# Self attention: k summed and cast on GpSimd in position 2, second half of the q projection and the turn of q one position later

## The diff under test

In steps 2 to 7, GpSimd sums the turned k and casts it into its stack in position 2; before, the sum of k was part of GpSimd's sum over 640 columns in position 4, and the cast was ScalarE's, in position 6. The second half of the q projection goes from position 2 to 3, VectorE's turn of q from 3 to 4, GpSimd's sum of q (now 512 columns) from 4 to 5, its cast of q from 5 to 6, and from step 3 on the low part of the next x from 5 to 3. Steps 0 and 1 do the same work in the same positions as before.

```diff
@@ -233,7 +233,7 @@
     s_hi3, s_q3lo, s_k3lo = sem("a_stack_hi"), sem("a_q3_lo"), sem("a_k3")
     s_t3, s_q3T, s_k3T = sem("a_stacks_transposed"), sem("a_q3T"), sem("a_k3T")
     s_s, s_mn, s_sub, s_p = sem("a_scores"), sem("a_min"), sem("a_minus_min"), sem("a_probs")
-    s_khi = sem("a_k3_hi")
+    s_khi, s_kadd = sem("a_k3_hi"), sem("a_k_rotated")
     s_pt, s_ptc, s_pv = sem("a_probs_transposed"), sem("a_prT"), sem("a_pv")
     s_sum, s_rs, s_rs16 = sem("a_sums"), sem("a_recip_sums"), sem("a_recip_wide")
     s_R, s_Rc = sem("a_recip_spread"), sem("a_recip_copied")
@@ -256,6 +256,12 @@
     def x_raw(b):
 
         return on[:].rearrange("p (c t) -> p c t", c=KC) if b == 1 else xT_raw[:]
+
+    def k_high():
+
+        return (k3[:].rearrange("p g two s -> p g (two s)").rearrange("p g (r s) -> p g r s", r=4)
+                [:, :, :, 0:DH1].bitcast(F32R),
+                rot[:, D:D + KV1].rearrange("p (g one d) -> p g one d", one=1, d=DH1).broadcast_to([P, G1, 4, DH1]))
 
     def normalised(b):
 
@@ -336,13 +342,19 @@
                                       .broadcast_to([P, R1, G1, DH1])).then_inc(s_rs16, 1)
             if j == 1 and live(t - 4) and t >= B + 2:
                 inverse_roots(t - 4)
-            if j == (3 if t == 1 else 4) and live(t):
+            if j == 2 and 2 <= t < B:
+                pool.wait_ge(s_k0, t + 3)
+                pool.wait_ge(s_k3lo, t)
+                nc.gpsimd.tensor_tensor(rot[:, D:D + KV1], rot_a[:, D:D + KV1], rot_b[:, D:D + KV1], ALU.add)\
+                    .then_inc(s_kadd, 1)
+                pool.wait_ge(s_kadd, t - 1)
+                pool.wait_ge(s_t3, 6 * t - 4)
+                nc.gpsimd.tensor_copy(*k_high()).then_inc(s_khi, 1)
+            if j == ((4, 3)[t] if t < 2 else 5) and live(t):
                 pool.wait_ge(s_rq, t + 1)
-                at_least(pool, s_k3lo, t)
                 at_least(pool, s_q3lo, t)
-                cs = slice(0, D if t < 2 else D + KV1)
-                nc.gpsimd.tensor_tensor(rot[:, cs], rot_a[:, cs], rot_b[:, cs], ALU.add).then_inc(s_rot, 1)
-            if j == 5 and live(t):
+                nc.gpsimd.tensor_tensor(rot[:, 0:D], rot_a[:, 0:D], rot_b[:, 0:D], ALU.add).then_inc(s_rot, 1)
+            if j == (5 if t < 2 else 6) and live(t):
                 pool.wait_ge(s_rot, t + 1)
                 at_least(pool, s_t3, 6 * t)
                 nc.gpsimd.tensor_copy(q3[:, :, 0:2 * DH1].bitcast(F32R).rearrange("p h (two d) -> p h two d", two=2),
@@ -353,7 +365,7 @@
                 nc.gpsimd.tensor_tensor(q3[:, :, 2 * DH1:3 * DH1],
                                         rot[:, 0:D].rearrange("p (h d) -> p h d", d=DH1),
                                         q3[:, :, 0:DH1], ALU.subtract).then_inc(s_q3lo, 1)
-            if j == (3, 1, 1)[t] if t < 3 else j == 5 and live(t + 1):
+            if j == (3, 1, 1)[t] if t < 3 else j == 3 and live(t + 1):
                 xT_lo(t + 1)
             if j == 3 and t == 2:
                 pool.wait_ge(s_o1_in, 16)
@@ -436,16 +448,10 @@
                 act.wait_ge(s_on, b + 1)
                 at_least(act, s_wout, b)
                 nc.scalar.copy(onT[0][:], normalised(b)[:].rearrange("p (c t) -> p c t", c=KC)).then_inc(s_onhi, 1)
-            if j == (4, 3)[t] if t < 2 else j == 6 and live(t):
-                if t < 2:
-                    act.wait_ge(s_k0, 2 * t + 2)
-                else:
-                    act.wait_ge(s_rot, t + 1)
+            if t < 2 and j == (4, 3)[t]:
+                act.wait_ge(s_k0, 2 * t + 2)
                 at_least(act, s_t3, 6 * t - 4)
-                nc.scalar.copy(k3[:].rearrange("p g two s -> p g (two s)").rearrange("p g (r s) -> p g r s", r=4)
-                               [:, :, :, 0:DH1].bitcast(F32R),
-                               rot[:, D:D + KV1].rearrange("p (g one d) -> p g one d", one=1, d=DH1)
-                               .broadcast_to([P, G1, 4, DH1])).then_inc(s_khi, 1)
+                nc.scalar.copy(*k_high()).then_inc(s_khi, 1)
 
         return step
 
@@ -502,10 +508,9 @@
                 nc.vector.reciprocal(rs, sums1[b % 2].rearrange("p g r -> p r g")).then_inc(s_rs, 1)
             if j == 1 and live(t):
                 dve.wait_ge(s_kv, t + 1)
-                at_least(dve, s_rot, t)
-                turned = turn(KVB, D, KV1, 2)
+                at_least(dve, s_kadd, t - 2)
+                turn(KVB, D, KV1, 2).then_inc(s_k0, 1)
                 if t < 2:
-                    turned.then_inc(s_k0, 1)
                     dve.wait_ge(s_k0, 2 * t + 1)
                     nc.vector.tensor_tensor(rot[:, D:D + KV1], rot_a[:, D:D + KV1], rot_b[:, D:D + KV1], ALU.add)\
                         .then_inc(s_k0, 1)
@@ -523,8 +528,9 @@
                 nc.vector.tensor_tensor(xnT[1][:, :, b * T:(b + 1) * T],
                                         KVB[:].rearrange("p (c t) -> p c t", c=KC),
                                         f32(xnT[0][:, :, b * T:(b + 1) * T]), ALU.subtract).then_inc(s_xnlo, 1)
-            if j == 3 and live(t):
+            if j == (3 if t < 2 else 4) and live(t):
                 dve.wait_ge(s_q, t + 1)
+                at_least(dve, s_rot, t)
                 turn(QB, 0, D, 0).then_inc(s_rq, 1)
             if j == 7 and t == 1:
                 dve.wait_ge(s_const, 32)
@@ -717,7 +723,7 @@
                 at_least(pe, s_y, t - 3)
                 at_least(pe, s_rq, t)
                 x_times(t, QB[:, 0:D // 2], wq, 0, D // 2)
-            if j == (0 if t == 1 else 2) and 0 < t < B:
+            if j == (0 if t == 1 else 3) and 0 < t < B:
                 x_times(t, QB[:, D // 2:D], wq, D // 2, D // 2).then_inc(s_q, 1)
             if j == 0 and t == 1:
                 pe.wait_ge(s_ident, 16)
```

## The computation

```python
q = (x @ Wq.T).reshape(b, t, H, DH).transpose(0, 2, 1, 3)
k = (x @ Wk.T).reshape(b, t, HKV, DH).transpose(0, 2, 1, 3)
v = (x @ Wv.T).reshape(b, t, HKV, DH).transpose(0, 2, 1, 3)
q = q * cos + _rotate_half(q) * sin
k = k * cos + _rotate_half(k) * sin
scores = jnp.einsum('bhgtd,bhkd->bhgtk', qg, k) / math.sqrt(DH)
attn = softmax(where(causal, scores, finfo.min))
out = einsum('bhgtk,bhkd->bhgtd', attn, v)...reshape(b, t, E) @ Wo.T
x = _layernorm(x + out)
```

## Where the time went without the edit

| what | value |
|---|---|
| median of three runs | 1063.23 us |
| lowest, highest | 1060.95, 1064.43 us |
| the profiled execution's own time | 1062.28 us |
| its span | 1060.3 us |
| TensorE clock granted over the span | 0.998 of full |
| TensorE busy | 1024.6 us, 97% |
| VectorE busy | 747.2 us, 70% |
| ScalarE busy | 503.7 us, 48% |
| GpSimd busy | 462.7 us, 44% |

### Its profile

How to read it: one execution, slowest core, us unless ns; L and a number is a source line. 1 busy time by engine, 2 the same in 40 slices (tenths; PEclk the granted TensorE clock), 3 DMA queues, 4 the chain that set the end, 5 groups by cost and what they waited for, 6 DMA issues and landing times.

```text
span 1060.3 us, 20511 instructions
## 1 busy us (share of the span) xinstructions
PE 1024.6 (97%) x6354; PEld 890.0 (84%) x6354; DVE 747.2 (70%) x2237; ACT 503.7 (48%) x1377; POOL 462.7 (44%) x560
## 2 busy tenths in 40 slices
PE   7899979999989999999999999999999999999998
PEld 6678857888878888888888888888888888888886
DVE  5789888654657576776767676767676767676884
ACT  5899987454424344434343444444343434343422
POOL 8676565699934243332424242424242424242052
PEclk9999999999999999999999999999999999999999
DMA  4301002225273637473646464656465554636102
GB/s 155 130 22 51 2 1 71 98 107 210 82 261 134 238 126 245 144 251 128 235 144 223 166 228 147 224 168 222 140 221 165 196 193 168 225 117 212 58 1 80
DMA packets 44844, 158.72 MB, mean 150 GB/s; under 512 B 4736, under 2 KB 21504, under 8 KB 32128
## 3 DMA queue, kind: packets, MB, share of 16 engines
q0 software_dynamic: 14240, 103.82, 28.4%
q1 hardware_dynamic: 30560, 54.37, 15.3%
HBM read 148.73 MB, written 9.44 MB: 149 GB/s over the span
## 4 chain that ended last, share of the span: by engine, by line
PE 83%; issue 4%; DVE 4%; ACT 3%; POOL 3%; DMA 1%; POOLq 0%; ACTq 0%; DVEq 0%
PE bank L1948 25%; PE bank L758 22%; PE bank L2110 16%; PE bank L2097 5%; PE bank L2080 5%; PE bank L2128 3%; PE bank L2087 2%; ACT pr L410 1%; PE bank L684 1%; PE bank L571 1%; POOL sm L326 1%; DVE sm L483 1%; DMA ring<-block_sums 1%; PE bank L2166 1%; PE bank L665 1%
## 5 line engine op out<-in xcount | busy, mean ns | idle before, releaser
L1339 ACT ACTIVATE pr<-sm,nmx 128x128 f32<-128x128 f32 x256 | 99.9, 391 | 168.9 <-DVE nmx L1595 168.5
L1046 POOL TENSOR_TENSOR bm<-mask,bias 128x512 f32<-128x512 f32 x64 | 84.9, 1327 | 162.1 <-DVE nmx L1595 158.5
L1645 DVE TENSOR_TENSOR acc<-acc,bank 128x512 f32<-128x512 f32 x128 | 86.2, 685 | 78.9 <-PE bank L2110 78.9
L1075 POOL TENSOR_TENSOR pool_gate<-eps 128x1 f32<-128x1 f32 x95 | 37.7, 397 | 235.9 <-PE bank L1948 235.9
L1948 PE MATMUL bank<-ring,wqk_hi 128*128 128x512 f32 x392 | 111.6, 406 | 4.9 <-DMA ring<-block_sums 2.2
L1613 DVE TENSOR_TENSOR wqk_lo<-qk_raw,wqk_hi 128x512 fp32r<-128x512 f32 x98 | 105.6, 1078 | 9.5 <-ACT wqk_hi L1369 9.5
L1332 ACT COPY v<-bank 128x256 f32<-128x256 f32 x124 | 45.9, 370 | 125.8 <-PE bank L758 78.7
L2110 PE MATMUL bank<-wo_hi,at_hi 128*128 128x512 f32 x256 | 100.7, 394 | 1.0 <-DVE acc L1645 1.0
L2110 PE MATMUL bank<-wo_lo,at_hi 128*128 128x512 f32 x256 | 100.1, 391 | 0.0
L2110 PE MATMUL bank<-wo_hi,at_lo 128*128 128x512 f32 x256 | 99.9, 390 | 0.0
L758 PE MATMUL bank<-wv_hi,cT_hi 128*128 128x256 f32 x512 | 88.4, 295 | 0.2 <-DVE wv_lo L1903 0.2
(11 more groups left out here) (295 smaller groups left out, 2587.7 us busy)
## 6 DMA issues: line engine op xcount, KB each, us to landing
ring<-block_sums POOLq DMA_DIRECT2D x96, 1024.0 KB, 5.2
qk_raw<-in_wqk SPq DMA_DIRECT2D x56, 256.0 KB, 5.3
o_raw<-in_wo SPq DMA_DIRECT2D x16, 512.0 KB, 3.4
v_raw<-in_wv SPq DMA_DIRECT2D x15, 512.0 KB, 4.6
block_sums<-stage SPq DMA_DIRECT2D x6, 512.0 KB, 4.2
acc<-in_x POOLq DMA_DIRECT2D x1, 2048.0 KB, 8.3
qk_raw<-in_wqk SPq DMA_DIRECT2D x4, 512.0 KB, 5.7
bias<-in_bias SPq DMA_DIRECT2D x16, 128.0 KB, 2.0
```

The costliest lines, as they stand in the source:

```text
L1046: nc.gpsimd.tensor_tensor(bm[:, s % 2], mask[:, HALF * (s // HG):HALF * (s // HG + 1), :], bias[:, i:i + 1, :].broadcast_to([P, HALF, T]), ...
L1339: e = nc.scalar.activation(pr[:, s % 2, k], sm[:, s % 2, k], ACT.Exp, bias=nmx[:, s % 2, k:k + 1], accum_out=sums[:, s % 2, k:k + 1])
L1645: nc.vector.tensor_tensor(acc[:, b], acc[:, b], PX[b % 2][:], ALU.add).then_inc(s_acc, 1)
```

## On the chip

About level: a run takes 0.42% more time than it did.

The change makes the kernel slower. The medians over the pooled runs (16 of each) are 1068.50 us with the change (1065.34 to 1070.87) against 1064.11 us before (1060.95 to 1067.31): a ratio of 1.0042, 95% interval 1.0031 to 1.0052, so 4.4 us by the medians. The forecast was 1062.0 us, from 1057.5 to 1066.0 us. The profiled execution after the change took 1065.34 us.

What follows compares the result with a forecast made beforehand. A chain through all engines, now with GpSimd in it, was taken to set the end. About 0.2 us a step, 1.2 us in six steps, took 1063.2 to 1062.0 us, range 1057.5 to 1066.0 us.

Steps and rivals of the forecast that it cites:

- TensorE idles only about 1 us a step: In steps 2 to 7 at most about 1 us of TensorE idle time each, some 6 us, can be won.
- VectorE starts position 3 about 1 us earlier: VectorE, idle 1.19 us before position 3's scores, can start them about 1 us earlier with the q half behind.
- GpSimd's list between the subtractions of positions 2 and 4: GpSimd's work from position 2's subtraction to position 4's ends near 113.25 instead of 113.45 us, about 0.2 us a step.
- the turn of q only keeps what lies behind it from speeding up: VectorE's turn of q delays position 5's minimum and the attention output's low part: nothing behind speeds up, gain 0.2 us.
- The way to the other side: Position 4's turn of q (1.4 us) delays minima and output product: 0.6 us a step lost, 1066.8 us; slower 0.25.

## Review

### Why the prediction was wrong

**The main cause.** The change is 4.4 us slower (1.0042, interval 1.0031 to 1.0052) because it makes each middle step of the self attention 0.74 us longer (20.15 to 20.89 us). What does it is the q part: the moves of the second half of the q projection, of VectorE's turn of q, and of GpSimd's sum and cast of q and low part of the next x. In each step a closed chain goes through TensorE's products, VectorE's minimum of position 4, the normalised attention output and its low part, and back to TensorE. VectorE's turn of q (1.20 us) now stands in this chain, ahead of the low part. What should pay for that, an earlier minimum of position 4, gave only 0.46 us. The moved half of the q projection no longer fills TensorE's wait for the exp of position 1, so TensorE idles 0.44 us there with that half still to do, and the scores of position 4 start 0.63 us later (15.56 rather than 14.93 us after the last low part). With the q part alone the step was 20.90 us; with the k part alone (k summed and cast on GpSimd in position 2) it was 20.15 us, and the whole ran at 0.9982 of before (0.9963 to 1.0000). With the whole change, but the turn placed behind the low part, the step was 19.96 us and the whole 0.9990 of before (0.9975 to 1.0004). With the projection half alone put back the step was 20.35 us.

**That TensorE idles only about 1 us a step, so that no more can be won.** No run here won more: the shortest step of any variant was 19.96 us, 0.2 us below before.

**That VectorE starts position 3 about 1 us earlier.** Right: counted from the end of the last low part, its minimum starts 13.0 us on rather than 13.9 us, and its 1.19 us of waiting are gone. But the wait only moved: behind that minimum VectorE idles 1.05 us for an exp and 0.45 us for the scores of position 4.

**That GpSimd's list between the subtractions of positions 2 and 4 limits the gain to 0.2 us.** The list was right in what it holds. The sum of k took 0.46 us (0.31 forecast), the cast 0.62 (0.61), nothing lay between the instructions (0.05 us each forecast), and the subtraction of position 4 started 4.34 us after that of position 2 (111.63 to 115.97 us) rather than 4.76 us, so 0.42 us earlier where 0.2 us were forecast. It wasn't what set the step: with this work on GpSimd and the turn behind the low part the step was 19.96 us.

**That the turn of q only keeps what lies behind it from speeding up, so that the gain of 0.2 us a step stands.** This is the step that failed. The prediction saw that the turn delays the low part of the attention output, and took it for a cap on the gain, since only the output product was thought to need it, and that starts later. In fact the product of probabilities and values in front of it, in the same position 6, waits for the low part too, as it writes the bank from which the low part is read (the wait on `s_onlo` in `pv`). Before the change the low part ended at 114.99 us and the weight load of this product began at 115.05 us: the low part was already the last thing waited for, with no slack. TensorE's work in front of it ended only 0.18 us before the product began, so there was little to win by an earlier low part either. So 1.20 us of turn had to be set against 0.46 us of earlier start, and the sum was a loss of 0.74 us, not a gain of 0.2 us.

**The way to the other side.** The prediction named it: the turn pushes back the minima of positions 5 and 6 and the output product by more than the early start gave, with 0.6 us a step and 1066.8 us. It gave slower only 0.25. The measured 0.74 us and 1068.5 us are just beyond that; the range ended at 1066.0 us, below its own strongest rival.

**What the sum left out.** The first two of the six steps lose more than the others: step 2 1.0 us and step 3 1.5 us. Step 2 has work of its own, VectorE's three low parts of the output weights. GpSimd's cast of q went behind a subtraction, its low part of q then ran beside these three, and they took 2.98 rather than 1.89 us. With the cast alone put back they took 1.88 us again, and the self attention, from GpSimd's first subtraction to the last residual sum, fell by 1.8 us (178.62 rather than 180.43 us); the middle step did not move. With the cast put back and the turn behind the low part, the three took 1.88 us too, but VectorE's low part of k ahead of them took 1.52 rather than 0.42 us, and step 2 stayed long (20.26 us). In step 3 the projection half put back alone won 1.03 us and the turn placed behind alone 0.86 us; what else adds to the 1.5 us there was not tried.

**What is taken back later.** The self attention is 5.8 us longer in the two profiles, the whole 3.2 us in them (spans of 1060.3 and 1063.5 us) and 4.4 us by the medians. In the two profiles the first low part of the cross attention's output starts 5.79 us later after the change (216.93 against 211.14 us) and the one near the end 3.27 us later (1004.15 against 1000.88 us). About 1.5 us of this go between 263 and 322 us, where the clock granted to TensorE fell in the profile of before alone (at 309 to 313 us, see below), and 0.95 us between 958 and 985 us, where TensorE idles 0.5 us at a load-fed product instead of 1.5 us. Across the variants the whole grew by 1.4 to 3.4 us less than the self attention in all but the q part alone, where it grew by 2.5 us more. Each variant has one profile, so the sizes for single variants are sure only for the self attention. Why the rest differs was not tried.

### What to carry to other kernels

In a pipeline where all engines are nearly full, look up each consumer of a result that a moved instruction will delay, a bank that is rewritten included, and ask how long before each consumer the result lies ready today. If that is 0.06 us, as here, the whole duration of what is put in front counts, and only the start that really comes earlier pays for it. Moving work into an engine's idle time helps only if what it is put in front of isn't awaited: here the projection half left a place where TensorE would otherwise wait for an exp and went to one ahead of the scores that VectorE waits for next.

### What the runs showed of the hardware

**GpSimd holds up some VectorE operations, for nearly as long as the two overlap.** The low part of k (128x256, both operands in SBUF) took 0.42 us with no GpSimd instruction beside it, 0.70 us with 0.42 us of overlap, 1.00 us with 0.73 us and 1.33 us with 1.06 us. Timeline of the changed kernel, VectorE and GpSimd:

```profile
123.26 1.33 DVE L549 TENSOR_TENSOR k<-rot,k 128x256 f32<-128x256 f32 x1
```

```profile
123.02 1.30 POOL L365 TENSOR_TENSOR q<-rot,q 128x512 f32<-128x512 f32 x1
```

GpSimd started first and ended at 124.32 us; VectorE's operation ended 0.27 us behind that. In each of the three cases it took about 0.15 us less than 0.42 us and the overlap together. The other way round, GpSimd's low part of q took 1.54 us where it began 0.03 us behind a low part of k. An operation with one operand in PSUM was not stretched: the first product of the turn of q took 0.68 us with a subtraction of GpSimd beside it all the time (116.05 us in the changed kernel). The Trainium skill, "SBUF — State Buffer", section "SBUF: two separate sides", has the rule: a VectorE operation with two SBUF inputs and a GpSimd operation that reads SBUF take a port pair in turn, each for its whole instruction, and the later one blocks. The trace agrees in the order and nearly in the length, with the times above. By that rule alone one would have put the 0.9 us in which VectorE stood still on the bill; the run that took them away showed that they cost nothing in the middle steps. The 1.1 us in step 2 did cost time.

**The granted clock fell for a few microseconds in six of the eight profiles, in different places.** Windows of the kernel before, then of the changed one, each just ahead of the fall and over it (window, its length, the busy times of TensorE, its weight loads, VectorE, ScalarE and GpSimd, then the granted clock, the DMA share and GB/s):

```profile
289.00:309.00 20.00, 17.23 (x111) 15.23 (x109) 11.71 (x25) 6.46 (x18) 10.56 (x14) 1.00 0.75 261
309.00:313.00 4.00, 3.51 (x9) 2.80 (x10) 0.55 (x1) 0.00 (x0) 0.49 (x2) 0.57 0.72 270
```

```profile
136.00:156.00 20.00, 15.34 (x105) 11.06 (x106) 17.16 (x85) 16.45 (x47) 12.25 (x16) 1.00 0.00 1
156.00:162.00 6.00, 5.55 (x36) 4.50 (x36) 5.22 (x24) 6.00 (x12) 4.47 (x4) 0.72 0.01 1
```

A mean of 0.57 is mostly the 1.2 GHz level with a short time at 2.4 GHz. TensorE had been busy 17.23 of the 20 us before the fall in the kernel before, and 15.34 of the 20 us before the one in the changed kernel. In the cross attention, where TensorE is the limit, 4 us at a mean of 0.57 cost up to 4 x 0.43 = 1.7 us, an estimate from these rows. In the self attention the fall of the changed kernel cost nothing that can be seen: the step around it (146.86 to 168.02 us) took 21.16 us, and the same step before the change, without a fall, 21.17 us. With the q part alone the clock fell at 46 to 52 us, in step 3, which took 20.54 us rather than 20.00 us; whether the fall has a part in that isn't known.
